# Criss-cross attention on one core: GpSimd's residual pieces move behind its turns of k

**Profile.** How to read it: one execution, slowest core, us unless ns; L and a number is a source line. 1 busy time by engine, 2 the same in 40 slices (tenths; PEclk the granted TensorE clock), 3 DMA queues, 4 the chain that set the end, 5 groups by cost and what they waited for, 6 DMA issues and landing times.

```text
span 3550.0 us, 72109 instructions
## 1 busy us (share of the span) xinstructions
PE 2886.0 (81%) x25884; PEld 1887.9 (53%) x25884; DVE 2043.7 (58%) x3124; ACT 1265.6 (36%) x3056; POOL 1869.0 (53%) x1844
## 2 busy tenths in 40 slices
PE   0699996967799997777689999586779999776666
PEld 0344444867544444677644444585744444466555
DVE  8676678642576678833367666863245555772222
ACT  0233335723133333743223333562413333372222
POOL 0598894000399997100169998400039999704444
PEclk9999998999899998999899999799989999898888
DMA  9799981499978886799978877799988999689999
GB/s 376 279 315 306 318 295 54 157 404 376 355 264 267 280 280 160 166 328 386 385 270 278 285 259 238 142 259 376 372 318 271 268 280 279 163 183 353 383 382 365
DMA packets 529067, 1018.33 MB, mean 287 GB/s; under 512 B 29088, under 2 KB 292256, under 8 KB 516000
## 3 DMA queue, kind: packets, MB, share of 16 engines
q1 hardware_dynamic: 277552, 579.92, 45.0%
q10 hardware_dynamic: 237552, 335.85, 25.5%
q0 software_dynamic: 13824, 100.67, 14.8%
HBM read 678.71 MB, written 438.30 MB: 315 GB/s over the span
## 4 chain that ended last, share of the span: by engine, by line
PE 62%; DMA 18%; DVE 8%; ACT 3%; issue 3%; SPq 2%; POOL 1%; ACTq 0%; POOLq 0%; DVEq 0%
PE banks L593 56%; DMA feed_tiles<-v_rows_scratch 13%; DMA region_w<-v_rows_scratch 2%; DVE region_c L1094 2%; SPq L450 2%; PE banks L618 2%; DVE region_b L1077 2%; DMA out_dram<-region_c 1%; DVE region_a L1158 1%; ACT region_c L870 1%; ACT region_a L868 1%; ACT region_c L884 1%; PE banks L680 1%; PE banks L681 1%; DVE region_c L1082 1%
## 5 line engine op out<-in xcount | busy, mean ns | idle before, releaser
L593 PE MATMUL banks<-region_w,region_b 128*128 128x512 f16 x6144 | 1411.1, 380 | 25.8 <-issue 25.8
L593 PEld LDWEIGHTS banks<-region_w,region_b 128*128 128x128 f16 x6144 | 596.9, 98 | 740.1 <-issue 61.7
L1175 DVE SCALAR_TENSOR_TENSOR region_c<-banks,region_c 128x512 f32<-128x512 f32 x512 | 345.2, 690 | 703.1 <-PE banks L593 364.8
L489 POOL TENSOR_SCALAR region_b<-region_b,vectors 128x512 f16<-128x512 f32 x240 | 181.6, 768 | 1009.5 <-DMA region_b<-x_dram 857.8
L818 ACT ACTIVATE region_b<-banks 128x512 f16<-128x512 f32 x512 | 306.5, 599 | 815.1 <-PE banks L593 813.0
L1048 DVE SCALAR_TENSOR_TENSOR region_b<-banks,region_b 128x512 f16<-128x512 f32 x512 | 352.4, 689 | 412.7 <-ACT region_b L818 408.7
L593 PE MATMUL banks<-region_b,region_w 128*128 128x128 f16 (+1 forms) x3840 | 501.0, 288 | 40.6 <-ACT region_c L884 22.2
L593 PE MATMUL banks<-region_a,feed_tiles 128*128 128x128 f16 x4512 | 306.6, 230 | 193.8 <-DMA feed_tiles<-v_rows_scratch 185.9
L593 PEld LDWEIGHTS banks<-region_b,region_w 128*128 128x128 f16 x3840 | 288.7, 100 | 228.1 <-ACT region_c L884 23.4
L593 PEld LDWEIGHTS banks<-region_a,feed_tiles 128*128 128x128 f16 x4512 | 278.5, 104 | 219.7 <-DMA feed_tiles<-v_rows_scratch 153.4
L884 ACT ACTIVATE region_c<-banks,vectors 128x512 f32<-128x512 f32 x512 | 341.5, 689 | 135.7 <-PE banks L593 86.7
(11 more groups left out here) (124 smaller groups left out, 3972.1 us busy)
## 6 DMA issues: line engine op xcount, KB each, us to landing
region_b<-x_dram SPq DMA_DIRECT2D x156, 1024.0 KB, 11.3
feed_tiles<-v_rows_scratch SPq DMA_DIRECT2D x268, 512.0 KB, 7.4
v_rows_scratch<-region_b ACTq DMA_DIRECT2D x128, 1024.0 KB, 6.7
out_dram<-region_c ACTq DMA_DIRECT2D x256, 512.0 KB, 8.7
out_dram<-x_dram POOLq DMA_DIRECT2D x96, 1024.0 KB, 11.4
feed_tiles<-x_dram SPq DMA_DIRECT2D x64, 1024.0 KB, 11.4
v_scratch<-region_b ACTq DMA_DIRECT2D x64, 1024.0 KB, 9.0
region_w<-v_rows_scratch SPq DMA_DIRECT2D x116, 512.0 KB, 7.2
```

The source lines that it names most:

```text
L489: nc.gpsimd.tensor_scalar(x_high[s][:, k], wide[:, k], norm_scale[:, k:k + 1], norm_bias[:, k:k + 1], ALU.mult, ALU.add).then_inc(pool_cha ...
L593: last = pe.matmul(dst, left[a](k), right[c](k), start=(at == 0), stop=(at == len(passes) - 1))
L1175: nc.vector.scalar_tensor_tensor(out=part, in0=bank4[:, s].rearrange("p (r n) -> p r n", r=R), scalar=ATT_DOWN, in1=part, op0=ALU.mult, op ...
```

**Old kernel.**

| | before |
|---|---|
| median time | 3553.35 us |
| lowest, highest | 3546.32, 3554.31 us |
| profiled execution: time, span | 3551.52 us, 3550.0 us |
| TensorE (PE) busy | 2886.0 us, 81% |
| VectorE (DVE) busy | 2043.7 us, 58% |
| GpSimd (POOL) busy | 1869.0 us, 53% |
| ScalarE (ACT) busy | 1265.6 us, 36% |
| chain that ended last | PE 62%, DMA 18%, DVE 8% |
| queue q0 (the residual pieces): share of 16 engines | 14.8% |

**Task.**

```python
n = _gn(x)                                   # 32 groups of channels
q, k, v = proj(Wq, bq), proj(Wk, bk), proj(Wv, bv)   # of n; q and k: 64 channels, v: 512
e_row = jnp.einsum('bchw,bchi->bihw', q, k)
e_col = jnp.einsum('bchw,bcjw->bjhw', q, k)
e_col = jnp.where(diag, -jnp.inf, e_col)
attn = jax.nn.softmax(jnp.concatenate([e_row, e_col], axis=1), axis=1)
a_row, a_col = (attn[:, :w], attn[:, w:])
out = jnp.einsum('bihw,bchi->bchw', a_row, v) + jnp.einsum('bjhw,bcjw->bchw', a_col, v)
return x + out
```

**Modification.** The first piece, `residual(0, 0)`, leaves the place between projection's first group and its first pair. The pieces of chunk 2 that stood behind every fourth turn of k leave the loop of turns. Behind the loop now stand `residual(0, 0)` and `residual(2, 0)`, then the wait for the column stack, then the other 15 pieces of chunks 2 and 3. Before, 4 pieces stood in the loop, 5 between the loop and the wait, and 7 behind it. The number of pieces is the same.

```diff
                 if b > 0:
                     for s in range(S):
                         pool.wait_ge(acc_out[s], STORED * b * KC + 16)
-                    residual(0, 0)
                 pair(0, 1, 0)
...
                         k_turn(k_low_cols[n], k_low_pairs, n).then_inc(k_turned, 1)
                     else:
                         high.then_inc(k_turned, 1)
-                    if b > 0 and n % 4 == 3:
-                        residual(2, n // 4)
                 if b > 0:
-                    for f in range(UNITS // 4, PIECES):
-                        residual(2, f)
-                    residual(3, 0)
+                    residual(0, 0)
+                    residual(2, 0)
                     pool.wait_ge(stack_in[1], (b + 1) * 3 * 16)
-                    for f in range(1, PIECES):
-                        residual(3, f)
+                    for k in (2, 3):
+                        for f in range(3 - k, PIECES):
+                            residual(k, f)
```

**Estimate beforehand.** VectorE was taken to pace the column scores, TensorE to bound projection, and full DMA engines to make spilled pieces costly in attention. Sum: 3553 - 20 + 105 = 3638 us, put at 3628 us for overlap, range 3575 to 3658.

**Outcome.** Change in run time: +1.8%.

The changed kernel took 3616.51 us (median of 4 runs, 3591.2 to 3620.37) against 3549.84 us before (3546.0 to 3554.31) in the same comparison: 1.0179 of the time before, 95% interval 1.0134 to 1.0224. Timed again later in three rounds, it took 3600.1 us against 3551.79 us: 1.0126, interval 1.0101 to 1.0150. So it is slower: by 1.8% in the first comparison, by 1.3% in the second.

A forecast was written before the change was run, and what follows sets the result against it.

The forecast's parts named there:

- Six or seven more pieces spill into attention: Behind the turns: about eight pieces fit before attention, so six or seven more than before run on into it.
- A spilled piece costs nearly its engine time: In attention, DMA engines full at share 1.04: 6.5 x 5.4 = 35 us per image, 105 us for three.
- In the last image GpSimd's late issues hold up its adding of x and so VectorE: Last image's attention: GpSimd must finish issuing before adding x to the sums, which can hold up VectorE; no size given.
- image 0's pattern: Column scores without pieces between turns: 60.6 us against 65.9 us in image 1; 5.3 us gained per image.
- 1 to 3 us at the join: Shift vectors passing through DRAM with quiet DMA queues: 1 to 3 us more gained per image.
- the single turn of 6.3 us that was counted: Column scores of image 1: one turn of q of 6.23 us against about 0.7 to 1.0 us for the others.
- The piece taken from projection's start gives nothing: Projection: TensorE bounds it and GpSimd has slack, so moving this piece gains nothing.
- The other way it could have ended: Attention: spilled pieces fill only gaps between loads, leaving the 20 us gain, 3533 us; faster by over 0.3%: chance 0.12.
- the 10 us that it took off again for overlap: Attention: part of the spill hides under TensorE's share of the chain, so 3628 us instead of 3638 us.

**Why the prediction was right in its direction, and which terms were off.**

The main cause of the outcome: by holding fifteen of the pieces that add x in DRAM back until the stack of shift vectors has landed, the change keeps GpSimd from issuing any for 34 us per image, where it had been 15 to 18 us, and seven pieces of 1 MB run on into attention, whose loads already keep the DMA engines nearly full. Attention of images 1, 2 and 3 grew by 28.3, 29.2 and 29.6 us, 87.1 us in all. With the seven pieces left out it took 271.0 us in images 1 and 2, as before the change (272.1 and 270.4 us), and the kernel 3513.4 us; with the wait alone removed from the changed kernel it took 274.0 and 269.3 us, and the kernel 3560.5 us instead of 3600.1 us.

The prediction said 3628 us, 3575 to 3658, slower with a chance of 0.82; the medians were 3616.5 us in the first comparison and 3600.1 us in the second. The stage times below are those of a traced run of 3591.2 us against a traced run of 3551.5 us before. Point by point:

- *Six or seven more pieces spill into attention.* Right: seven in image 1 were issued from 1491.6 us on, and the exponentials ended at 1492.0 us; before the change none was issued in attention.
- *A spilled piece costs nearly its engine time, 5.4 us, 35 us per image and 105 us in all.* The mechanism was right in images 1 and 2, the size too high. The seven pieces held 38 us of all engines in the first 85 us of attention of image 1, 5.4 us each, and attention grew by 28 to 30 us, 4.1 us a piece; in three images 87 us. The engines were taken to be full from the share of 1.04 in attention's second chunk, but in its first 85 us before the change the share was 0.95, and over the whole stage it rose from 1.02 to 1.05. (The 5.5 us a piece had also been read from 42 us of engine time over 7 pieces issued, which gives 6.0; the 8.45 MB moved in that time are 8.1 pieces and give 5.2.)
- *In the last image GpSimd's late issues hold up its adding of x and so VectorE.* Right, and more than a side effect: VectorE stood 53.2 us until GpSimd's first addition, which came at 3260.72 us, right behind the last piece, where it had stood 26.9 us before the change. These 26.3 us are most of the 29.6 us of this image, and the chain of waits runs through GpSimd's issues and not through loads. The sum priced this image at engine time like the others, and that came near, as both ways wait for the same seven pieces.
- *Without pieces between the turns, each image gains 5.3 us as in image 0's pattern, and 1 to 3 us at the join; about 20 us in all.* This term was the one mis-sized most, at less than half. The column scores of images 1 to 3 gained 35.2 us and the join and exponentials 6.6 us, together 41.8 us. (At the join the gain lay in image 3 alone, 6.5 us, where the shift vectors' transfer took 6.3 us before the change and 1.8 us after; in images 1 and 2 it had taken 1.8 us already.) The step that failed here was to take image 0 of the kernel before as the pattern: there the first two turns of q had themselves been held up, 8.2 us against 2.3 us once the pieces had left the loop. In images 1 to 3 that is 6.7 to 7.1 us each, beside the single turn of 6.3 us that was counted. The sign was there before the change: the chain called 9.96 us in image 0 and 10.65 us in image 1 "issue" ahead of the first products of the column scores, and VectorE's first two turns ended just behind them.
- *The piece taken from projection's start gives nothing.* Nothing was gained, as forecast: moved alone, it left the time at 0.9999 of before (0.9985 to 1.0013). But together with the wait it is one of the seven pieces that reach attention, some 4 us per image at the 4.1 us above (an estimate; no run put it back alone).
- *The other way it could have ended, spilled pieces that fill only gaps, 3533 us.* It fell: attention grew by 87.1 us. But free engine time did take part of the pieces, about 10 of their 38 us in image 1 (an estimate: the share went from 1.02 of 272.1 us to 1.05 of 300.4 us).

The too high price (by 18 us) and the too low gain (by 22 us) both pushed the forecast up, and the 10 us that it took off again for overlap made up for a quarter of that. So the forecast was 75 us of loss, and the stages of the traced run add up to 39 us. It comes nearest to the first median, 67 us above the kernel before, because the untraced runs of that comparison took 23 to 32 us more than the traced one, and why they did stays open. That nearness is luck; the sign and the mechanism are not.

The gain at the column scores is real, and neither place that was tried for the pieces kept it. With the four pieces moved directly behind the turns and nothing held back, the column scores still took 52.2 us instead of 64, but the shift vectors' two transfers through DRAM took 8.2 and 7.5 us instead of 1.8 and 1.9 us, join and exponentials grew to 79.4 us, and the kernel took 0.9992 of the time before. The work of the pieces was tried in three places, and each of them is paid: between the turns it goes with turns of VectorE that are held up, beside the join it holds up small transfers, in attention it holds up the loads. More pieces beside projection were not tried. There TensorE is busy 428 of 439 us at a DMA share of 0.79, and taking one piece out gained nothing, so it is the place to try next.

**What to carry to other kernels.**

In this kernel background DMA work cost nothing that showed only beside projection, where the DMA share is 0.79 and a piece taken away gained nothing. When you hold it back, find out in which stage the last of it will now run, and price it there. Look for short transfers on the chain beside it: 96 KB landed in 1.8 us alone and in 8.2 us beside the pieces. And when you take one stage as the undisturbed pattern for another, check first that its own instructions all have their shortest duration, and read what stands behind a long "issue".

**What the runs showed of the hardware.**

- VectorE's SBUF copy (128x512 int32) takes 0.7 us alone and was held up to 6.3 us by a run of GpSimd copies in which it started, in each of images 1 to 3 of the kernel before. In the variants without pieces between GpSimd's copies the longest one in images 1 to 3, behind the first two, took 1.4 us. Why GpSimd's copies shut VectorE out for a whole run, and why in images 1 to 3 they did so only where pieces stood between them, was not found. Behind a piece the records of GpSimd's copies overlap by 0.1 to 0.3 us and elsewhere by 0.05 us; but in image 0 of the kernel before, with no piece and an overlap of 0.05 us, the first two turns were held for 8.2 us all the same, so the overlap is not the whole reason.
- The same pair of first turns took 8.2 us in image 0 in most traces and 3.1 us in others, of kernels that do the same there, and even of the same kernel in two runs. What decides it was not found; small shifts in time are a guess.
- While 1 MB accumulating pieces ran, transfers of 96 KB needed 8.2 to 13.3 us to land, and 1.8 us when they did not.
- An accumulating piece of 1 MB from DRAM to DRAM took 5.4 us of all 16 DMA engines (14.5% of 3589.6 us for 96 pieces) and lengthened attention by 4.1 us. Attention's own loads and stores had kept the engines at a share of 0.95 in its first 85 us.
